# Router on split operands, divisions in another order, softmax weights scaled on ScalarE in a two-layer decoder

### What does this kernel compute?

```python
# second block, per head: softmax, values, output
att = softmax(einsum('bxhd,byhd->bhxy', q, k) * scale)
x = x + einsum('bhxy,byhd->bxhd', att, v).reshape(B, SQ, H) @ Wout.T + bout
# third block
logits = xt @ router_w.T
scores, idx = top_k(softmax(logits), 2)
gate[n, idx] = scores / sum(scores)
h = einsum('nh,ehd->end', xt, up_proj)
out = einsum('ne,enh->nh', gate, einsum('end,edh->enh', silu(h[..., :D]) * h[..., D:], down_proj))
# fifth block, 8 heads, latents = this core's 128 rows
attn = softmax(einsum('bhid,bhjd->bhij', q * s, k))
x = x + (attn @ v).reshape(b, n, INNER) @ Wout
```

### What was edited?

The router multiplies the same split 16-bit operands as `ups`, in three passes, with its weights split once by ScalarE and VectorE; the 32-bit copies of the transposed rows (`copy2`) are gone. In the second block VectorE's order becomes both divisions of half 1, then both additions and statistics, then both normalisations; `turn2(0)` moves behind the last half's loop body, and `divide0(2, 0)` behind `low2(1)`. In the fifth block the scores of the third head are issued ahead of the first transposes, the last head's values go to bank 4 and no longer wait for the copy of the head before, and the softmax weights are scaled on ScalarE; VectorE only inverts the sum. The declarations of `rthl` (two planes of 8 columns, 16 bit) and of the semaphores (three new, one gone) are left out here.

```diff
@@ -558,11 +561,6 @@
                 part = PARTS2[h]
                 act.activation(xhl[:, 0, part], B(TURN2_BANK[h])[:, 0:part.stop - part.start], ACT.Copy, scale=X_UP).then_inc(x2_high, 1)
 
-            def copy2(h):
-                act.wait_ge(x2_low, h + 1)
-                part = PARTS2[h]
-                act.activation(xT[:, part], B(TURN2_BANK[h])[:, 0:part.stop - part.start], ACT.Copy).then_inc(xT2_copied, 1)
-
             def normal2(h):
 
                 act.wait_ge(shift2, h - 1)
...
@@ -592,15 +590,13 @@
                     expert_weights(1)
                 exp0(h, 0, 0)
                 exp0(h, 0, 1)
-                if h == 3:
-                    high2(0)
                 exp0(h, 2, 0)
                 exp0(h, 2, 1)
                 if h == 1:
                     magnitudes()
-            copy2(0)
+                    act.activation(rthl[:, 0, :], w_mid[:, M_RT:M_RT + NE], ACT.Copy, scale=W_UP).then_inc(rt_high, 1)
+            high2(0)
             high2(1)
-            copy2(1)
 
             def second_weight(b):
 
...
@@ -658,8 +654,6 @@
                     weigh(n - 2)
                 if n == 5:
                     high2(2)
-                if n == 6:
-                    copy2(2)
                 if n == 8:
                     second_weight(1)
                 if n == 10:
...
@@ -751,12 +745,19 @@
                     act.wait_ge(pv_ready, h - 1)
                 act.activation(pT1[:, h % 2, 0:TB, :], pair[h % 3][:, 0:SEQ].rearrange("p (c q) -> p c q", q=P), ACT.Copy).then_inc(tp_copied, 1)
 
+            def scale_p(h):
+                act.wait_ge(sum_turned, h + 1)
+                act.activation(pr1[:, h % 3, :], pr1[:, h % 3, :], ACT.Copy, scale=sm1[:, 1, h:h + 1]).then_inc(p_scaled, 1)
+
             exp1(0)
             exp1(1)
+            scale_p(0)
+            scale_p(1)
             for h in range(H1):
                 copy_p(h)
                 if h + 2 < H1:
                     exp1(h + 2)
+                    scale_p(h + 2)
 
             act.activation(warm[:, :], ones[:, 0:1], ACT.Gelu)
 
...
@@ -970,9 +971,13 @@
                 ins.then_inc(zT2_ready, 1)
 
             def router(b):
-                pe.wait_ge(xT2_copied, b + 2)
+                pe.wait_ge(x2_low, b + 2)
+                if b == 0:
+                    pe.wait_ge(rt_low, 1)
                 for t in range(TB * b, TB * b + TB):
-                    ins = mm(B(LG_BANK[b])[:, NE * (t % TB):NE * (t % TB) + NE], xT[:, P * t:P * t + P], w_mid[:, M_RT:M_RT + NE], start=True, stop=True)
+                    for p, (x, w) in enumerate(PASSES):
+                        ins = mm(B(LG_BANK[b])[:, NE * (t % TB):NE * (t % TB) + NE], xhl[:, x, P * t:P * t + P], rthl[:, w, :],
+                                 start=(p == 0), stop=(p == 2))
                 ins.then_inc(lg_ready, 1)
 
             def rest():
...
@@ -989,9 +994,6 @@
                 b, e = n // NE, n % NE
                 if n == 0:
                     pe.wait_ge(up_low, 4)
-                    pe.wait_ge(xT2_copied, 1)
-                if n == 1:
-                    pe.wait_ge(xT2_copied, 2)
                 if n == 2:
                     pe.wait_ge(lg_read, 1)
                 if e == 0:
...
@@ -1066,7 +1068,6 @@
                 less_max(h, (0, 1))
                 values0(h - 1, 0)
                 if last:
-                    turn2(0)
                     values0(h - 1, 1)
                     out0(h - 2)
                 products0(h, 0, (2,), None if last else 4 * h + 6)
...
@@ -1078,6 +1079,7 @@
                 if h == 2:
                     out0(0)
                 values0(h - 1, 2)
+            turn2(0)
             values0(HALF - 1, 0)
             turn2(1)
             values0(HALF - 1, 1)
...
@@ -1220,9 +1222,9 @@
             def values1(h):
                 pe.wait_ge(tp_copied, h + 1)
                 pe.wait_ge(tc_copied, h + 1)
-                if h >= 1:
+                if 1 <= h < H1 - 1:
                     pe.wait_ge(o1_copied, h)
-                o = B(6)[:, 0:P]
+                o = B(4 if h == H1 - 1 else 6)[:, 0:P]
                 for c in range(KCH):
                     rows = P if c < TB else CTX
                     ins = mm(o, kvX[0:rows, c, :], pT1[0:rows, h % 2, c, :], start=(c == 0), stop=(c == TB))
...
@@ -1236,11 +1238,12 @@
 
             scores1(0)
             scores1(1)
+            scores1(2)
             pe.wait_ge(qk_low, 4)
             pe.wait_ge(kv_made, 1)
             for h in range(H1):
                 turn_p(h)
-                if h + 2 < H1:
+                if 3 <= h + 2 < H1:
                     scores1(h + 2)
                 if h >= 1:
                     values1(h - 1)
...
@@ -1465,7 +1468,8 @@
             def read_logits(b):
                 ts = slice(TB * b, TB * b + TB)
                 dve.wait_ge(lg_ready, b + 1)
-                dve.tensor_copy(lg[:, ts, :], B(LG_BANK[b])[:, 0:TB * NE].rearrange("p (t e) -> p t e", e=NE)).then_inc(lg_read, 1)
+                dve.tensor_scalar(lg[:, ts, :], B(LG_BANK[b])[:, 0:TB * NE].rearrange("p (t e) -> p t e", e=NE), UP_BACK, None,
+                                  ALU.mult).then_inc(lg_read, 1)
 
             def choose(b):
 
...
@@ -1541,17 +1545,19 @@
                     dve.tensor_scalar(cmv[:, 2:3], cmv[:, 1:2], EPS, None, ALU.add).then_inc(ctx_ve, 1)
                 max0(4 * h + 7)
                 negate_max(h + 1)
+            dve.wait_ge(rt_high, 1)
+            dve.scalar_tensor_tensor(rthl[:, 1, :], w_mid[:, M_RT:M_RT + NE], W_UP, rthl[:, 0, :], ALU.mult, ALU.subtract).then_inc(rt_low, 1)
+            divide0(1, 0)
+            divide0(1, 1)
             add_out0(0)
             variances2(0)
-            divide0(1, 0)
-            normal2(0)
-            divide0(1, 1)
-            low2(0)
             add_out0(1)
             variances2(1)
+            normal2(0)
             normal2(1)
+            low2(0)
+            low2(1)
             divide0(2, 0)
-            low2(1)
             divide0(2, 1)
             divide0(3, 0)
             divide0(3, 1)
...
@@ -1741,10 +1747,9 @@
                 link(dve.tensor_reduce(mx1[:, 0, h:h + 1], pair[h % 3][:, 0:KEYS], AX.X, ALU.max))
                 dve.tensor_scalar(mx1[:, 1, h:h + 1], mx1[:, 0, h:h + 1], -S1_BACK, None, ALU.mult).then_inc(max_ready, 1)
 
-            def scale_p(h):
+            def invert(h):
                 dve.wait_ge(p_ready, h + 1)
-                link(dve.reciprocal(sm1[:, 1, h:h + 1], sm1[:, 0, h:h + 1]))
-                dve.tensor_scalar(pr1[:, h % 3, :], pr1[:, h % 3, :], sm1[:, 1, h:h + 1], None, ALU.mult).then_inc(p_scaled, 1)
+                dve.reciprocal(sm1[:, 1, h:h + 1], sm1[:, 0, h:h + 1]).then_inc(sum_turned, 1)
 
             def copy_pc(h):
                 dve.wait_ge(tp_ready, h + 1)
...
@@ -1754,19 +1759,20 @@
 
             def copy_o(h):
                 dve.wait_ge(pv_ready, h + 1)
-                dve.tensor_copy(oT1[:, h % 2, :], B(6)[:, 0:P]).then_inc(o1_copied, 1)
+                dve.tensor_copy(oT1[:, h % 2, :], B(4 if h == H1 - 1 else 6)[:, 0:P]).then_inc(o1_copied, 1)
 
             max1(0)
             max1(1)
-            scale_p(0)
+            invert(0)
+            invert(1)
             for h in range(H1):
                 copy_pc(h)
-                if h + 1 < H1:
-                    scale_p(h + 1)
                 if h + 2 < H1:
                     max1(h + 2)
                 if h >= 1:
                     copy_o(h - 1)
+                if h + 2 < H1:
+                    invert(h + 2)
             copy_o(H1 - 1)
 
 
```

More of the change, by code:

```diff
@@ L175, in program @@
         uphl = sb("uphl", [P, 2, NE, 2 * FE], F16)
+        rthl = sb("rthl", [P, 2, NE], F16)
         qk0 = sb("qk0", [P, 3])
@@ L278, in program @@
         up_high, up_low = sem("up_high"), sem("up_low")
+        rt_high, rt_low = sem("rt_high"), sem("rt_low")
         rot_ready = sem("rot_ready")
@@ L294, in program @@
         var2, rstd2, shift2, z2_ready, zT2_ready = sem("var2"), sem("rstd2"), sem("shift2"), sem("z2_ready"), sem("zT2_ready")
-        x2_high, x2_low, xT2_copied = sem("x2_high"), sem("x2_low"), sem("xT2_copied")
+        x2_high, x2_low = sem("x2_high"), sem("x2_low")
         x_biased = sem("x_biased")
@@ L314, in program @@
         sc_ready, max_ready, p_ready, p_scaled = sem("sc_ready"), sem("max_ready"), sem("p_ready"), sem("p_scaled")
+        sum_turned = sem("sum_turned")
         tp_ready, tp_copied, tc_copied = sem("tp_ready"), sem("tp_copied"), sem("tc_copied")
```

### Where does the old version spend its time?

One profiled execution on the slowest core, in us unless ns is written; L12 is line 12 of the kernel. 1 busy time (PEld: TensorE's weight loads), 2 busy tenths in 40 slices (PEclk: granted clock), 3 DMA queues, 4 the chain that ended last, 5 costly groups with the idle time before them and its releaser, 6 DMA issues.

```text
span 172.6 us, 3512 instructions; the slowest of 8 cores (169.1 to 172.6 us)
## 1 busy us (share of the span) xinstructions
PE 158.2 (92%) x1304; PEld 106.0 (61%) x1304; DVE 129.2 (75%) x370; ACT 96.2 (56%) x217; POOL 29.1 (17%) x72
## 2 busy tenths in 40 slices
PE   6979988999999989999899999989997599999982
PEld 2336833535556546777677776547964368899871
DVE  0288768678697778995999998779899957774660
ACT  2159155476762645399786979277663625656021
POOL 3073368760001010030002000500003000000110
PEclk9999999999999999999999999999999969999999
DMA  4619995000000000000000000000000000000000
GB/s 83 186 32 277 287 351 235 2 4 0 0 6 4 0 4 0 0 0 6 0 0 4 0 2 0 0 4 0 2 0 0 0 0 4 0 0 4 0 0 15
DMA packets 1832, 6.52 MB, mean 38 GB/s; under 512 B 331, under 2 KB 664, under 8 KB 1432
## 3 DMA queue, kind: packets, MB, share of 16 engines
q1 hardware_dynamic: 1528, 6.15, 11.3%
q10 hardware_dynamic: 288, 0.16, 0.4%
HBM read 6.24 MB, written 0.07 MB: 37 GB/s over the span
## 4 chain that ended last, share of the span: by engine, by line
PE 62%; DVE 19%; ACT 6%; DMA 4%; issue 4%; POOL 3%; DVEq 0%; ACTq 0%
PE banks L1005 12%; PE banks L1020 9%; PE banks L1228 6%; PE banks L948 4%; DMA X<-in_x 4%; PE banks L918 4%; PE banks L1210 3%; PE banks L1217 3%; PE banks L784 2%; POOL rs L369 2%; PE banks L879 2%; PE banks L1031 2%; PE banks L779 2%; DVE mx L1383 2%; PE banks L794 2%
## 5 line engine op out<-in xcount | busy, mean ns | idle before, releaser
L369 POOL TENSOR_TENSOR rs<-ve,half 128x2 f32<-128x2 f32 (+3 forms) x14 | 12.3, 879 | 127.9 <-DVE ve L1415 34.8
L784 PE MATMUL banks<-dense 128*128 128x512 bf16 (+1 forms) x93 | 25.4, 392 | 1.4 <-POOL dense L359 1.3
L1005 PE MATMUL banks<-xhl,uphl 128*128 128x512 f16 x96 | 23.3, 379 | 0.0
L633 ACT ACTIVATE turned<-banks,gate 128x128 f32<-128x128 f32 x60 | 17.3, 381 | 1.8 <-PE banks L1020 1.3
L1020 PEld LDWEIGHTS banks<-w_dn,hid 128*128 128x128 f32 x128 | 16.5, 191 | 2.8 <-issue 1.2
L1020 PE MATMUL banks<-w_dn,hid 128*128 128x128 f32 x128 | 17.1, 276 | 0.2 <-ACT turned L633 0.2
L1383 DVE TENSOR_REDUCE mx<-banks 128x8 f32<-128x616 f32 x16 | 12.7, 797 | 5.1 <-PE banks L879 4.9
L551 ACT ACTIVATE turned<-banks 103x1024 f32<-103x1024 f32 (+1 forms) x16 | 12.2, 810 | 7.0 <-PE banks L931 7.0
L784 PEld LDWEIGHTS banks<-dense 128*128 128x128 bf16 x93 | 9.3, 110 | 11.0 <-issue 4.2
L1005 PEld LDWEIGHTS banks<-xhl,uphl 128*128 128x128 f16 x96 | 9.3, 100 | 8.1 <-issue 0.4
L1500 DVE SCALAR_TENSOR_TENSOR hid<-banks,queries 128x512 f32<-128x512 f32 x16 | 11.0, 685 | 1.1 <-ACT queries L622 1.1
(11 more groups left out here) (271 smaller groups left out, 316.7 us busy)
## 6 DMA issues: line engine op xcount, KB each, us to landing
bias<-in_rows SPq DMA_DIRECT2D x1, 1152.0 KB, 12.7
w_up<-in_up SPq DMA_DIRECT2D x1, 1024.0 KB, 10.9
w_heads<-in_heads SPq DMA_DIRECT2D x1, 1024.0 KB, 15.4
w_mid<-in_mid SPq DMA_DIRECT2D x1, 676.0 KB, 7.7
X<-in_x SPq DMA_DIRECT2D x2, 256.0 KB, 7.0
w_dn<-in_down SPq DMA_DIRECT2D x1, 512.0 KB, 11.7
w_ffn<-in_ffn SPq DMA_DIRECT2D x1, 512.0 KB, 13.5
early<-in_early SPq DMA_DIRECT2D x1, 487.0 KB, 8.2
```

The source lines that it names most:

```text
L369: pool.tensor_tensor(o, i, half[0:o.shape[0], 0:o.shape[1]], ALU.pow).then_inc(done, 1)
L633: ins = act.activation(weighted[:, n % 2, P * i:P * i + P], B(DOWN_BANK[n % 2])[:, P * i:P * i + P], ACT.Copy, scale=gate[:, t, e:e + 1])
L784: mm(B(o)[:, 0:width], dense[:, 0:P], dense[:, 0:width], start=True, stop=True)
L1005: ins = mm(o, uphl[:, w, e, FE * s:FE * s + FE], xhl[:, x, SEQ * b:SEQ * b + SEQ], start=(p == 0), stop=(p == 2))
```

### What were the times without the change?

| | |
|---|---|
| median of 3 runs | 173.63 us (173.4 to 185.03) |
| the profiled execution's own time | 174.39 us |
| its span, slowest core (core 7) | 172.6 us (other cores from 169.1) |
| busy: PE, DVE, ACT, POOL | 158.2, 129.2, 96.2, 29.1 us |
| chain that ended last, by engine | PE 62%, DVE 19%, ACT 6% |
| L1005 (`ups`), L1020 (`downs`), L1228 (`values1`) of that chain | 12%, 9%, 6% |
| second block's last half and the router | about 50 to 86 us |
| second cross attention | about 134.6 to 161 us |

### What was expected?

The prediction took TensorE to bound the kernel around the change. Its terms, +1.0 - 0.1 - 0.3 - 0.4, summed to +0.2 us, no change: 173.8 us, range 172.1 to 175.5.

### What happened to the run time?

Slower: a run takes 3.0% more time than it did.

The changed kernel takes 178.87 us (median of 5 runs, 177.21 to 179.97), the kernel before 173.63. The ratio is 1.030, interval 1.027 to 1.034: slower. The forecast was 173.8 us. Some executions have the cores of one die at a lower clock and take longer; the ratios leave them out as far as they can, so a ratio is not always the quotient of the two medians.

The account below looks back on a forecast made before the run.

Parts of the forecast that it names:

- one wait of TensorE, for the normalised rows: Third block's start: TensorE waits for half 0's normalised rows, some 0.7 us where it waited 0.55, +0.15 us.
- The logits: Third block: divisions ahead of the logits' reading move it from 67.89 to about 69.4; TensorE about 1.0 us late in all.
- The router: Second router: saves its 0.51 us wait, pays some 0.4 us for four more small products, -0.1 us.
- The second cross attention: Fifth block: ScalarE scales head 0 some 0.8 us later, idle stretch stays near 2 us, half clock expected again.
- The steady period: Second cross attention: TensorE stays busy, ScalarE's five scalings of about 0.65 us fit in, so the period holds.
- The last head's bank: Second cross attention: the last head's values save the 0.25 us wait and what surrounds it, 0.4 us gained.
- the term of +0.3 us for the scores issued early: Second cross attention: third head's scores fill some of TensorE's idle stretch; gain 0 to 1.0 us, likeliest 0.3.
- The way to slower that was named: Second cross attention: ScalarE's chain delays each head's copy, period grows 0.5 us over six heads, 176.8 us; slower chance 0.05.

### Why was the prediction wrong?

The forecast was no change, 173.8 us; the kernel went from 173.6 to 178.9.

- **The main cause was missed.** In the second block the change puts both divisions of half 1 ahead of the addition of half 0 on VectorE. The prediction priced that order by one wait of TensorE, for the normalised rows: +0.15 us. This step failed, since it did not ask who else waits for that addition. The transposes of the last half's maxima (`turn_neg(3)`) write the bank that the addition reads, and the code has a wait for it right ahead of them. Before, the addition was done 0.8 us ahead of them; now it ran 3.0 us later and TensorE idled 2.23 us on every core. With the addition alone moved back ahead of the divisions, and all else of the change kept, the kernel took 173.8 us, 0.9985 times the kernel before; with this order alone put into the kernel before it took 180.2 us, 1.046 times (1.027 to 1.064). The wait that was priced did not grow: 0.50 us for 0.55 where the clock held.
- **The wait was the smaller part.** TensorE's granted clock fell from 1.00 to 0.50 (2.4 to 1.2 GHz) in or behind the wait on five of eight cores of the profiled execution, for 3.4 to 10.2 us, and the stretch behind it, up to the third block's first products, took up to 13.27 us for 9.49. With the same wait filled with products of no use, the clock held there on all cores and the kernel took 175.65 us, 1.009 times the kernel before: about 0.9% is the wait, 2.1% the clock. The prediction looked for a fallen clock only in the second cross attention, where the page before showed one. The Trainium skill's page "TensorE: Matmul & The Clock Gate", section "What's actually happening", names two states of the gate, 1.2 and 2.4 GHz; this trace agrees, since cut into pieces of 0.4 us the stretch from 54 to 66 us shows 0.50 or 1.00 in all but those that hold a change.
- **The logits.** It was said that the divisions, moved behind the last of the row work (`low2(1)`), would delay the reading of the router's logits by 1.5 us and put TensorE 1.0 us late by the third block's third product group (`ups(2)`), which needs their bank. The mechanism is there: the reading came 1.0 us later, counted from `turn_neg(3)` on a core whose clock held, and TensorE waits 1.08 us for it. TensorE is late by only 0.68 us (9.49 for 9.55, then 4.59 for 3.85), since the stretch from `ups(0)` to `ups(1)`, which holds the first router, shrank from 2.12 to 1.61 us.
- **The router.** Four more products were to cost 0.4 us more, and the 0.51 us wait for the copy to be saved, 0.1 in all. They cost less: twelve 16-bit products of 8 columns span 0.45 us, the eight 32-bit ones spanned 1.06. The stretch from `ups(2)` to the first key transpose of the second cross attention, which holds the second router, shrank by 0.91 us; what of it lies beyond the wait and the products stays open.
- **The second cross attention.** The first transposes came 0.78 us later (0.8 forecast), behind an idle stretch of 2.04 us for 2.02, and the clock fell there on six of eight cores, where three had it before: right. The steady period stayed 2.72 us a head: right. The last head's bank brought 0.41 us (0.4 forecast): its values start 1.34 us behind those of the head before, for 1.75. What failed is the term of +0.3 us for the scores issued early. The first values came 0.10 us earlier, but the third head's transposes then waited 0.29 us for ScalarE's scaling, and the first head's period was 3.01 us for 2.51. In all, from the first key transpose to the last product, the gain was 0.1 us where the clock held (37.06 for 37.15), against 0.7 forecast; where it fell, the stretch took 37.85 to 38.12 us for 38.35 to 38.60. With the softmax weights scaled on VectorE again, it took 36.75: the move to ScalarE cost 0.3 us here.
- **The range.** 172.1 to 175.5 us had no room for a new wait of this kind, nor for a clock that falls anew. The way to slower that was named, a period longer by 0.5 us over six heads from ScalarE's chain, occurred in one head only.

Without the missed wait the sum was near, in part by luck. It gave +0.2 us, and the kernel with the addition put back is level with the one before within 0.5%. But the gain at the router was put 0.8 us too low, that of the cross attention 0.6 too high and the loss at the logits 0.3 too high, and these errors cancel in part: where the clock held, the stages add up to -0.3 us.

### What carries over to other kernels?

When an operation is moved back on an engine, look up every semaphore that it raises and ask of each waiter, on other engines too, how much slack it had: a release of a reused PSUM bank counts like data. A TensorE wait of some 2 us has to be priced twice, by its length and by what the stages behind it cost at half clock on the worst of eight cores; here the second was some twice the first. If such a wait can't be avoided, products of no use inside it are cheap: here they gave back 2.1 of 3.0%.

### What did the runs show of the hardware?

One wait of the same length, 2.23 us on each core, left the clock at 1.00 on three cores and brought it to 0.50 on five, for 3.4 us on three of them, 6.8 on one and 10.2 on one; with this order alone in the kernel before six fell, with all of the change but the softmax weights scaled on VectorE again, seven. The fall came anywhere from 0.8 us before the end of the wait (core 3) to 1.9 us behind it, with TensorE at work again (core 6). All these cores run the same program, so what a core gets isn't told by its program alone, and a single core's trace can show a harmless wait.

The second cross attention shows the same. Behind its idle stretch of 2.02 to 2.05 us the clock fell on three of eight cores in the kernel before, on six in the changed kernel, on seven with the addition moved back, on six with the order alone in the kernel before and on one with the wait of the second block filled with products of no use, each in one profiled execution. An idle stretch of 1.26 us there, with the softmax weights scaled on VectorE again, brought no fall on any of eight.

On TensorE twelve 16-bit products of 8 columns (0.45 us) are cheaper than eight 32-bit ones (1.06 us, both at full clock).
